# Seven and five slots for the experts' weights, and the last weighing on VectorE behind ten gathers in a row

**Profiler page.** The page is one execution under the profiler, slowest core; times in us unless marked ns, Lnnn a source line. Parts: engine busy times, 40 slices in busy tenths (PEclk is TensorE's granted clock), DMA queues, the critical chain, the costliest instruction groups (busy, mean ns, idle before and its releaser), DMA issues.

```text
span 1226.7 us, 15515 instructions
## 1 busy us (share of the span) xinstructions
PE 1077.8 (88%) x5833; PEld 776.6 (63%) x5833; DVE 712.3 (58%) x1261; ACT 530.4 (43%) x893; POOL 357.1 (29%) x277
## 2 busy tenths in 40 slices
PE   3998998799999989899999777879999988997991
PEld 2854657788888355689889555568987643443330
DVE  7555757866672668564445799957435562442440
ACT  2353644433233556354323355545440124674660
POOL 6003000045433444544303477720000040000028
PEclk9998998899999989999999888989999789998995
DMA  8985101133223111122329243021320943689833
GB/s 240 260 216 206 61 1 35 35 71 71 59 75 101 5 2 2 2 71 70 76 88 242 86 113 83 4 76 69 134 69 23 391 120 105 214 287 362 291 95 108
DMA packets 97480, 141.65 MB, mean 115 GB/s; under 512 B 47379, under 2 KB 47501, under 8 KB 96783
## 3 DMA queue, kind: packets, MB, share of 16 engines
q1 hardware_dynamic: 38798, 84.03, 20.2%
q0 software_dynamic: 49568, 40.52, 15.2%
q10 hardware_dynamic: 9042, 16.13, 4.2%
HBM read 111.57 MB, written 28.88 MB: 115 GB/s over the span
## 4 chain that ended last, share of the span: by engine, by line
PE 67%; DVE 19%; ACT 5%; DMA 3%; issue 3%; POOL 2%; ACTq 1%; SPq 0%; POOLq 0%; DVEq 0%
PE bank L476 18%; PE bank L737 13%; PE bank L837 6%; PE bank L465 6%; PE bank L541 5%; PE bank L547 3%; PE bank L851 3%; PE bank L565 3%; DVE YT L1682 3%; DVE negmax L1706 2%; PE bank L764 2%; DMA EWS<-in_L_ffn_expert_w_dram 2%; DVE YT L1698 1%; PE bank L588 1%; PE bank L800 1%
## 5 line engine op out<-in xcount | busy, mean ns | idle before, releaser
L1013 POOL DMA_INDIRECT pair_table<-ATTRS,idx x80 | 170.2, 2127 | 306.7 <-DMA pair_table<-ATTRS,idx 188.7
L476 PE MATMUL bank<-YHIGH,WHIGH 128*128 128x314 f32 (+1 forms) x576 | 180.8, 314 | 13.3 <-DVE YLOW L1472 5.5
L476 PE MATMUL bank<-YHIGH,WLOW 128*128 128x314 f32 (+1 forms) x576 | 177.5, 308 | 0.0
L476 PE MATMUL bank<-YLOW,WHIGH 128*128 128x314 f32 (+1 forms) x576 | 177.5, 308 | 0.0
L476 PEld LDWEIGHTS bank<-YHIGH,WHIGH 128*128 128x128 f32 x576 | 110.2, 191 | 17.7 <-issue 11.9
L837 PE MATMUL bank<-EWS,ZB 128*64 x288 | 102.0, 498 | 9.7 <-ACT EW1B L1371 8.8
L476 PEld LDWEIGHTS bank<-YLOW,WHIGH 128*128 128x128 f32 x576 | 109.9, 191 | 0.2
L476 PEld LDWEIGHTS bank<-YHIGH,WLOW 128*128 128x128 f32 x576 | 109.8, 191 | 0.0
L1298 ACT ACTIVATE ARENA<-bank,COLS 128x314 f32<-128x314 f32 (+1 forms) x96 | 49.7, 522 | 120.0 <-PE bank L476 120.0
L737 PE MATMUL bank<-WHIGH,HTHIGH 128*125 128x512 f32 x240 | 96.0, 400 | 0.0
L737 PE MATMUL bank<-WHIGH,HTLOW 128*125 128x512 f32 x240 | 95.3, 397 | 0.0
(11 more groups left out here) (357 smaller groups left out, 2305.6 us busy)
## 6 DMA issues: line engine op xcount, KB each, us to landing
EWS<-in_L_ffn_expert_w_dram SPq DMA_DIRECT2D x16, 1536.0 KB, 15.1
W<-in_L_mix_W_dram SPq DMA_DIRECT2D x16, 1024.0 KB, 5.3
EWS<-in_L_ffn_expert_w_dram SPq DMA_DIRECT2D x16, 768.0 KB, 12.9
pair_table<-zero POOLq DMA_DIRECT2D x5, 2441.4 KB, 43.6
ARENA<-pair_table POOLq DMA_DIRECT2D x5, 2187.5 KB, 11.4
W<-in_L_gnn_W_dram SPq DMA_DIRECT2D x8, 1024.0 KB, 5.3
slot_in<-zero POOLq DMA_DIRECT2D x18, 256.0 KB, 3.5
slot_out<-EXPB ACTq DMA_DIRECT2D x18, 256.0 KB, 5.1
```

The source lines that it names most:

```text
L476: ins = pe.matmul(b[:, 0:n], Wp[:, w, k, m * 128:(m + 1) * 128], X[:, k, n0:n0 + n], start=(k == 0 and i == 0), stop=(k == KD - 1 and i == 2))
L1013: pool.indirect_dma_start(out=pair_table[:, :], out_offset=bass.IndirectOffsetOnAxis(ap=idx[:, j:j + 1], axis=0), in_=VC[:, j, :], in_offs ...
```

**Starting point.**

| what | value |
|---|---|
| median time of the launch | 1226.78 us |
| the profiled execution: its time, its span | 1228.6 us, 1226.7 us |
| TensorE busy over the span | 1077.8 us (88%) |
| VectorE, ScalarE, GpSimd busy over the span | 712.3, 530.4, 357.1 us |
| one steady turn (L819 to L819 in the chain, 1104.95 to 1113.75) | 8.80 us |
| first expert matmul, last expert matmul start | 1023.0 us, 1199.1 us |
| TensorE busy in 1090 to 1120, in 1120 to 1153, in 1153 to 1185 | 28.68 of 30, 24.54 of 33, 32.00 of 32 us |
| DMA rate in the same three stretches | 345, 372, 119 GB/s |
| mean VectorE add into `MX`, 125x512 (L1799) | 689 ns |
| start of the last store of the output (L961) | 1224.04 us |

**Reference program.**

```python
def _L0_ffn_ref(x, ...):                       # x: (1, 625, 512), E = 16, I = 384, K = 2
    xf = x.reshape(-1, shape[-1])
    h = xf @ shared_w1 + shared_b1
    t = swiglu5(h, ...)
    z = t @ shared_w2 + shared_b2
    gate_probs = jax.nn.softmax(xf @ gate_w + gate_b, -1)
    w, idx = jax.lax.top_k(gate_probs, K)
    w = w / jnp.sum(w, axis=-1, keepdims=True)
    cw = jnp.sum(jax.nn.one_hot(idx, E, dtype=xf.dtype) * w[..., None], axis=1)
    he = jnp.einsum('nd,edh->enh', xf, expert_w1) + expert_b1[:, None, :]
    te = swiglu5(he, ...)
    oe = jnp.einsum('enh,ehd->end', te, expert_w2) + expert_b2[:, None, :]
    y = jnp.einsum('ne,end->nd', cw, oe)
    return (y + z).reshape(shape)
...
x = x + _L0_ffn_ref(_layernorm(x, axis=-1)[None], ...)[0]
```

**Modification.** The hidden ring has 7 slots and the output ring 5. For that the ring begins earlier in SBUF and ends in the area of the bias rows. Its first slot is shared with the shared expert's first weights, so expert e uses slot (e + 1) % 7. Six hidden and four output loads are issued up front as before; the seventh hidden load waits until the shared expert's hidden products have been read, the fifth output load until its last output has. The bias rows of the turns move to the area of `YT`. At the end GpSimd issues the ten gathers one after the other, and VectorE does the weighing and adding, two fused operations per tile, after its turns.

```diff
-S1, S2 = 6, 4
+S1, S2 = 7, 5
+LATE1, LATE2 = S1 - 1, S2 - 1
...
-        EWS = nc.alloc_sbuf_tensor_at("EWS", [128, S1 * EW1_WORDS + S2 * EW2_WORDS], F32, offset=offset["ARENA"] - 4 * EARLIER)
+        EWS = nc.alloc_sbuf_tensor_at("EWS", [128, S1 * EW1_WORDS + S2 * EW2_WORDS], F32, offset=offset["QK"] + 4 * 2392)
         EW1 = EWS[:, 0:S1 * EW1_WORDS].rearrange("p (s k n) -> p s k n", s=S1, k=KD)
+        SW1 = EWS[:, 0:EW1_WORDS].rearrange("p (k n) -> p k n", k=KD)
...
+        def hidden_slot(e):
+
+            return (e + 1) % S1
...
-        ROWS = [nc.alloc_sbuf_tensor_at("ROWS0", [128, RW], F32, offset=offset["ROWB"])[:, :], YTFREE[:, 0:RW], FREE[:, 0:RW]]
+        ROWS = [YTFREE[:, r * RW:(r + 1) * RW] for r in range(3)]
+        GATHERED = nc.alloc_sbuf_tensor_at("GATHERED", [BLOCKS, RW], F32, offset=offset["ROWB"])[:, :]
...
-        GOT = ARENA[0:P, 0:T * 2 * D].rearrange("p (t c d) -> p t c d", t=T, c=2)
+        GOT = EWS[0:P, 3 * EW1_WORDS:3 * EW1_WORDS + T * 2 * D].rearrange("p (t c d) -> p t c d", t=T, c=2)
...
             sp.wait_ge(vec_filled, RV.count(("x2", GNN, 3, T - 1)))
-            for e in range(max(S1, S2)):
-                if e < S1:
-                    load_hidden(e)
-                if e < S2:
+            for e in range(LATE1):
+                load_hidden(e)
+                if e < LATE2:
                     load_output(e)
             sp.wait_ge(slots_filled, 16 * 2 * T)
             for b in range(2):
                 sp.dma_start(XG[b], slot_in[b * ROWS_TURN:(b + 1) * ROWS_TURN, :]).then_inc(xg_loaded[b], 16)
             sp.wait_ge(rows_placed, 16)
+
+            sp.wait_ge(vec_drained, RV.count(("sh", T - 1, 1)))
             for i, r0 in enumerate((0, BLOCK)):
                 sp.dma_start(ROWS[0][r0:r0 + BLOCK], turn_rows[i].partition_broadcast(BLOCK)).then_inc(row_loaded[0], 16)
+            load_hidden(LATE1)
+            sp.wait_ge(vec_filled, RV.count(("so", T - 1)))
+            load_output(LATE2)
             sp.wait_ge(routed, 1)

             for e in range(NE):
                 if e + S1 < NE:
                     past = sp.value_load(PAST1[0:1, e:e + 1], min_val=1, max_val=TURNS)
-                    sp.wait_ge(ew1_loaded[e % S1], 16 * (e // S1 + 1))
+                    sp.wait_ge(ew1_loaded[hidden_slot(e)], 16 * hidden_loads(e))
                     sp.wait_ge(h_filled, past)
                     load_hidden(e + S1)
...
             for t in range(T):
-                sp.wait_ge(weighed, 4 * t + 4)
+                sp.wait_ge(y_ready, t + 1)
...
-            def weigh_tokens(t):
-                pool.wait_ge(gathered[t], 16 * 2)
-                for c in range(2):
-                    nc.gpsimd.tensor_scalar(GOT[:, t, c, :], GOT[:, t, c, :], CW[:, t, c:c + 1], 1.0, ALU.mult, ALU.mult).then_inc(weighed, 1)
-                pool.wait_ge(weighed, 4 * t + 2)
-                nc.gpsimd.tensor_tensor(GOT[:, t, 0, :], GOT[:, t, 0, :], GOT[:, t, 1, :], ALU.add).then_inc(weighed, 1)
-                pool.wait_ge(weighed, 4 * t + 3)
-                nc.gpsimd.tensor_tensor(MX[:, t, :], GOT[:, t, 0, :], MX[:, t, :], ALU.add).then_inc(weighed, 1)
-
             for t in range(T):
                 for c in range(2):
                     pool.indirect_dma_start(out=GOT[:, t, c, :], out_offset=None, in_=slot_out[:, :],
                                             in_offset=bass.IndirectOffsetOnAxis(ap=SLOT[:, 2 * t + c:2 * t + c + 1], axis=0)).then_inc(gathered[t], 16)
-                if t:
-                    weigh_tokens(t - 1)
-            weigh_tokens(T - 1)
...
+            for t in range(T):
+                dve.wait_ge(gathered[t], 16 * 2)
+                then(V.scalar_tensor_tensor(out=MX[:, t, :], in0=GOT[:, t, 0, :], scalar=CW[:, t, 0:1], in1=MX[:, t, :], op0=ALU.mult, op1=ALU.add))
+                V.scalar_tensor_tensor(out=MX[:, t, :], in0=GOT[:, t, 1, :], scalar=CW[:, t, 1:2], in1=MX[:, t, :], op0=ALU.mult, op1=ALU.add)\
+                    .then_inc(y_ready, 1)
```

More of the change, by code:

```diff
@@ L211, in gps_layer @@
         ZG = EXPB[0:P, :].rearrange("p (t d) -> p t d", t=T)
-        XAGAIN = QK[0:P].rearrange("p a k n -> p (a k n)")[:, 0:T * D].rearrange("p (t d) -> p t d", t=T)
+        XAGAIN = QK[0:P].rearrange("p a k n -> p (a k n)")[:, 2400:2400 + T * D].rearrange("p (t d) -> p t d", t=T)
         QT, KT = QK[:, 0], QK[:, 1]
@@ L273, in gps_layer @@
         assert offset["W"] == offset["ARENA"] + 4 * 10240
[L274 to L278, removed]
+        FREE = nc.alloc_sbuf_tensor_at("FREE", [128, 2392], F32, offset=offset["QK"])
+        SW2 = FREE[:, 0:1536].rearrange("p (k n) -> p k n", k=KI)
+        SB1 = FREE[0:P, 1536:2304]
         SB2 = ATTRS[0:P, 768:1280]
-        GATEB = FREE[0:P, 5376:5392]
-        SACT = FREE[0:P, 5392:5400]
-        GATEW = FREE[:, 5400:5464].rearrange("p (k e) -> p k e", k=KD)
-        EWS = nc.alloc_sbuf_tensor_at("EWS", [128, S1 * EW1_WORDS + S2 * EW2_WORDS], F32, offset=offset["ARENA"] - 4 * EARLIER)
+        GATEB = FREE[0:P, 2304:2320]
+        SACT = FREE[0:P, 2320:2328]
+        GATEW = FREE[:, 2328:2392].rearrange("p (k e) -> p k e", k=KD)
+        EWS = nc.alloc_sbuf_tensor_at("EWS", [128, S1 * EW1_WORDS + S2 * EW2_WORDS], F32, offset=offset["QK"] + 4 * 2392)
         EW1 = EWS[:, 0:S1 * EW1_WORDS].rearrange("p (s k n) -> p s k n", s=S1, k=KD)
+        SW1 = EWS[:, 0:EW1_WORDS].rearrange("p (k n) -> p k n", k=KD)
         EW2 = EWS[:, S1 * EW1_WORDS:].rearrange("p (s k n) -> p s k n", s=S2, k=KI)
@@ L291, in gps_layer, with hidden_loads @@
         EW2B = SW2
+        def hidden_slot(e):
+            return (e + 1) % S1
+        def hidden_loads(e):
+            return sum(hidden_slot(x) == hidden_slot(e) for x in range(e + 1))
         def pair_of(area, base, size):
@@ L339, in gps_layer @@
         STORES, STORESF = TRB[:, 966:968].bitcast(I32), TRB[:, 968:970]
-        GATHERED = ROWS[0][0:BLOCKS]
         BLKS1 = TRB[:, 744:744 + BLOCKS].bitcast(I32)
@@ L344, in gps_layer @@
         ROUND = TRB[:, 864:864 + BLOCKS]
+        BLKE = TRB[:, 984:984 + BLOCKS]
         PASTF = TRB[:, 912:928]
         PAST1, PAST2 = TRB[:, 928:944].bitcast(I32), TRB[:, 944:960].bitcast(I32)
-        GOT = ARENA[0:P, 0:T * 2 * D].rearrange("p (t c d) -> p t c d", t=T, c=2)
+        GOT = EWS[0:P, 3 * EW1_WORDS:3 * EW1_WORDS + T * 2 * D].rearrange("p (t c d) -> p t c d", t=T, c=2)
         PRM = sb("PRM", [NE + 1, 8])
@@ L365, in gps_layer @@
         gathered = [sem(f"gathered{t}") for t in range(T)]
-        o_filled, o_drained, weighed, outputs_stored, y_stored = sem("o_filled"), sem("o_drained"), sem("weighed"), sem("outputs_stored"), sem("y_stored")
+        o_filled, o_drained, y_ready, outputs_stored, y_stored = sem("o_filled"), sem("o_drained"), sem("y_ready"), sem("outputs_stored"), sem("y_stored")
         XT_BANK, H_BANK, TT_BANK, O_BANK = [banks[0], banks[1]], [banks[2:4], banks[4:6]], banks[6], banks[7]
@@ L923, in load_hidden @@
             def load_hidden(e):
-                sp.dma_start(EW1[:, e % S1], A["L0_ffn_expert_w1"][e].rearrange("(k p) n -> p k n", p=128)).then_inc(ew1_loaded[e % S1], 16)
+                sp.dma_start(EW1[:, hidden_slot(e)], A["L0_ffn_expert_w1"][e].rearrange("(k p) n -> p k n", p=128)).then_inc(ew1_loaded[hidden_slot(e)], 16)
             def load_output(e):
@@ L1072, in hidden_arrived @@
             def hidden_arrived(e):
-                pool.wait_ge(ew1_loaded[e % S1], 16 * (e // S1 + 1))
+                pool.wait_ge(ew1_loaded[hidden_slot(e)], 16 * hidden_loads(e))
                 nc.gpsimd.tensor_tensor(zero[0:1, 8 + e:9 + e], zero[0:1, 2:3], zero[0:1, 3:4], ALU.add).then_inc(ew1_ready, 1)
@@ L1078, in output_arrived @@
                 nc.gpsimd.tensor_tensor(zero[0:1, 32 + e:33 + e], zero[0:1, 2:3], zero[0:1, 3:4], ALU.add).then_inc(ew2_ready, 1)
[L1080 to L1083, removed]
+            for e in range(LATE1):
+                hidden_arrived(e)
+                if e < LATE2:
                     output_arrived(e)
+            hidden_arrived(LATE1)
+            output_arrived(LATE2)
             for e in range(NE):
@@ L1938, in block_tables @@
             def block_tables():
[L1941 to L1946, removed]
+                then(V.tensor_scalar(BLKE, BLKF, 1.0, None, ALU.add))
+                then(V.tensor_copy(BLKN, BLKE))
+                for blks, place, most, n_slots in ((BLKS1, BLKE, NE, S1), (BLKS2, BLKF, NE - 1, S2)):
+                    then(V.tensor_scalar(ROUND, place, float(n_slots), None, ALU.is_ge))
+                    for n in range(2, most // n_slots + 1):
+                        then(V.scalar_tensor_tensor(out=ROUND, in0=place, scalar=float(n * n_slots), in1=ROUND, op0=ALU.is_ge, op1=ALU.add))
+                    then(V.scalar_tensor_tensor(out=blks, in0=ROUND, scalar=-float(n_slots), in1=place, op0=ALU.mult, op1=ALU.add))
                 ct = CMP[:, 0:NE * TURNS].rearrange("p (e b) -> p e b", e=NE)
```

**Effect.** The kernel now needs 1.4% less time.

The kernel after takes 1210.81 us in the median (1206.56 to 1212.43, 4 runs), beside 1227.47 us for the kernel before (1225.69 to 1228.71, 4 runs). The ratio is 0.986, with a 95% interval of 0.9829 to 0.9891: 16.7 us faster. The forecast was 1201 us.

The account below looks back on a forecast made before the run. The prediction took the experts' turns as bound by TensorE at 8.80 us each except for one stall, followed by GpSimd's broken gathers at the end. It summed 1226.8 - 10 - 15.8 = 1201 us, range 1196 to 1208.

Parts of the forecast that it names:

- The stall in the turns: Experts' turns, tenth to fourteenth L819: 47.8 us where four steady turns take 35.2; 10 of the 12.6 us lost are won.
- one slot's head start: Expert weight rings: one more slot each lets every load go out one expert earlier, by about a turn (8.8 us).
- The end: From GpSimd's first gather: unbroken gathers, last landing and two VectorE passes take 20.7 us in place of 36.5; 15.8 won.
- VectorE's late start: At the end: VectorE's last turn comes some 12 us after the first gather, ahead of the last landing, costing nothing.
- The strongest way to a slower kernel: First turns held 19 us by late seventh and fifth loads, whole stall kept, gathers slowed: about 1231 us; slower 0.01.
- the sum: Whole kernel: 1226.8 - 10 - 15.8 = 1201 us, from the stall and the end.
- the range: Whole kernel: 1196 to 1208 us around the predicted 1201 us.

**Why the prediction was right and wrong.**

The main cause of the gain is the end of the kernel. GpSimd no longer weighs and adds between the gathers, and the stretch from the first gather to the end fell from 39.5 to 25.8 us, 13.7 us. With this change alone the kernel took 1213.94 us beside 1228.71 (ratio 0.9885, 0.9851 to 0.9919). The second part is the deeper rings, which shorten the stretch from the first steady turn of the experts to the first gather by 4.9 us, from 152.65 to 147.75; alone they gave 1221.22 us (ratio 0.994, 0.9918 to 0.9963). Together these are 18.6 us; the profiled execution after reached its first turn 2.3 us later than that of before, and 16.3 us are left.

- **Direction, and where the change acts:** right. The forecast put both gains on the path to the end and let them add up. Each part alone left the other's stretch as it was: 39.4 us from first gather to end with the rings alone, 153.1 us from first turn to first gather with the end alone.
- **The stall in the turns, 12.6 us, of which 10 were to be won:** this term was sized wrongly; 4.9 us were won. The forecast had seen that the DMA engines were nearly full, and still took one slot's head start, about a turn of 8.8 us for every load, for nearly the whole stall. For the hidden weights the head start came: those of expert 12 (counted from 0) were issued 67.7 us behind the first turn instead of 76.4, and ScalarE's wait of 9.9 us for them vanished. But the output weights of that expert were issued only 4.5 us earlier (84.3 instead of 88.8): SyncE had to wait until the last output matmuls of a turn had freed their slot, at 1121.1 us. Then they took 17 us to arrive, behind the other loads. They arrived 101.1 us behind the first turn (107.8 before), and ScalarE wanted them at about 94. A stall of 7.7 us remained: 4.5 us of idle TensorE, 3.0 us from matmuls at a granted clock of 0.50 after it, and 0.2 at the edges. With refills of 1.31 MB in place of 2.36 MB an expert, issued at the same times, that stall went to nothing and the stretch shrank by another 7.7 us (one run, 1200.11 us). So what stayed hangs on the bytes that have to pass in a stretch where the DMA share is 1.01 to 1.04; whether an earlier issue of the same bytes would have ended it too, no run tried, and none deepened one ring alone. The forecast read one wait, the first, and didn't ask which item would be late next once that wait was gone. Its own evidence held the answer. The transfer of 18.9 us that it set beside ScalarE's wait of 9.9 us did not end that wait: the hidden weights had landed at 1124.8 us, and the transfer, issued at 1123.33 us and landed at 1142.3, was that of expert 12's output weights, for which ScalarE waited another 4.16 us in the kernel before.
- **The end, 36.5 us to become 20.7, so 15.8 won:** the mechanism was right and the size 2.1 us too large. The tenth gather started 14.35 us after the first (13.7 forecast) and landed 7.2 us later (5.4 forecast, the value of a gather with one other ahead of it; the fourth of before, with three ahead, took 6.1). The two passes took the 1.5 us forecast, and the last store took 2.7 us from the last addition to the end of the span instead of 3.0. The forecast also held that VectorE's late start costs nothing. VectorE was indeed done with its turns at 1196.1, before the last landing at 1206.2, but the first two tiles had been gathered by 1191.7 and 1195.3 us by then. They and the third (1198.1) were weighed without a pause between them, and their stores started at 1197.6, on top of the last gathers. With all stores held back the last gather landed after 6.0 us (one run): about 1.2 us of the excess were the stores. How much of that VectorE's late start caused is not shown, as the third tile's stores would fall there in any case.
- **The strongest way to a slower kernel,** late seventh and fifth loads that hold the first turns: it did not come. The two loads were issued at 1010.7 and 1023.1 and had landed by 1018.8 and 1028.8, and the first ten turns keep 8.8 us.
- **Range and sum:** the sum had -25.8 us, and the two traces give -18.6 in the parts the change touches. Five of the missing 7.2 are the stall, two the end. The upper end of the range, 1208 us, left room for 7 of them. The measured median, 1210.81 us, lies another 2.8 us above it; the one profiled execution has 2.3 us of this kind before the first turn, where the kernels differ by scatter: that part ended at 1031.3, 1032.2, 1033.8, 1034.0, 1034.6 and 1036.9 us in the traces of six kernels (before, after and the four changed ones) whose work there is all but the same. The 2.3 us between the two main traces lie within that and are not charged to the change.

The page "DMA: Bandwidth & Descriptors" of the Trainium skill, section "Issuing engines are not separate DMA queues", says that transfers started by different engines run on the same 16 DMA engines and interleave. This case agrees: ScalarE's stores of results landed 5.2 us after their issue in the median, and 3.5 us when only SyncE's refills of weights were made smaller; and GpSimd's last gather landed 7.2 us after its start beside SyncE's stores of the output, and 6.0 us without them.

**What to carry to other kernels.**

Before crediting a deeper prefetch with a wait, work out the bytes that must pass up to each later need and their arrival at the measured rate: where the DMA engines are already full, one more slot can move the first late item only, and the next one becomes the wait, as here. Each ring's head start counts for itself: here 8.7 us for the hidden weights and 4.5 us for the output weights. A serial chain of gather, weigh and add on one engine is worth splitting even if the other engine starts late, but the first tiles' stores then bunch up on the last gathers, so take the last landing from a gather with as many others ahead of it and stores beside it, and not from one of a pair.

**What the runs showed of the hardware that was not expected.**

- A wait of 4.5 us on TensorE cost 3.0 us more behind it: 2.6 us by six matmul pairs 0.86 us apart instead of 0.43 at a granted clock of 0.50, and 0.4 us on the next two. In the kernel before, the stretch from 1122 to 1130 shows a mean clock of 0.61 behind the first stall. A stall's price here was more than half as much again as its idle time.
- A row gather of a 125-row tile landed 4.0 us after its start with none before it, 5.4 us with one other before it and 6.1 us as the fourth (the kernel before), and 7.2 to 7.5 us as the tenth in a row, 1.5 to 1.9 us apart, beside stores of the output (7.19, 7.39 and 7.47 in three kernels; 6.01 in the one with no stores beside it).
- Stages that the change does not touch differ by up to 5.6 us between profiled executions (first turn at 1031.3 to 1036.9 us), a third of the gain measured here. Marks inside the stage told the parts apart where the totals of single runs would not have.
